# A recurrent cell's direction weights multiplied into its gate weights on chip, with the reciprocal degrees as broadcast rows and the biases as three extra products

### What does this kernel compute?

```
feat_in  = h @ W_in.T  + b_in
feat_out = h @ W_out.T + b_out
a_in  = seg_mean(feat_in[src], dst)     # sum over a node's edges / max(count, 1)
a_out = seg_mean(feat_out[dst], src)
a  = concat(a_in, a_out)                # 256 wide
gi = a @ w_ih.T + b_ih ;  gh = h @ w_hh.T + b_hh      # 384 wide: r, z, n
r = sigmoid(i_r + h_r) ; z = sigmoid(i_z + h_z) ; n = tanh(i_n + r * h_n)
h' = (1 - z) * n + z * h
```

### Which lines change?

- At the start, two bias columns are loaded in place of two broadcast bias rows. Behind the degree products PE multiplies each bias column with its half of `w_ih` (one output row of 384), turns `W_in` and `W_out`, and, once DVE has copied these, multiplies them with their halves of `w_ih`. DVE (`fuse_weights`) replaces `wih` by the products and writes the bias rows into three tiles `gate_bias`, each bias as a rounded row and a row with the rest, so four rows are not zero.
- The degrees `inv` and `has` are computed ahead of the 124 transposed pieces. PE turns them (two transposes ahead of piece 4), DVE copies them (behind piece 8), SP stores them in device memory (behind piece 16).
- In the cell, SP loads for each group the reciprocal degrees as rows broadcast to 128 partitions (two transfers of 256 KB) and the "has an edge" rows broadcast to 64 partitions each (two transfers of 128 KB), into two buffers. DVE multiplies the two sums by the broadcast rows straight into `aT` (two operations on 128x512). PE adds the biases by three products `gate_bias` times `has_wide`.
- Gone are the products with `W_in`, `W_out` (line 1333), the bias tiles (1019), the operation on each tile (1981), the turning (1340) and its copy (1027).

```
 PE   cell_rows(g)     # the 8 turning products of line 1326 stay
-         t_.matmul(PS[:, 1 + k, x * D:(x + 1) * D], agg, W(name), ...)          # x 8
- PE   cell_turn(g)    # 8 transposes of a2
 PE   cell_gates(g)
+         pe.wait_ge(s[f"cell_in{g % 2}"], 64 * (g // 2 + 1))
+         for x, at in enumerate((4, 5, 6)):
+             t_.matmul(PS[:, at, 0:w], gate_bias[x], has_wide[:, g % 2, 0:w], start=(at == 6), stop=False)
- ACT  c_.activation(hb[:, t, x, :], V(name), ACT.Copy, scale=has[...])           # x 8
- ACT  cell_turned(g): c_.activation(aT[g % 2][:, k, 0:w * P], PS[:, 1 + k, 0:w * P], ACT.Copy)
 DVE  cell_rows(g)
-         v_.scalar_tensor_tensor(a2[:, t, x, :], PS[...], inv[...], hb[...], ALU.mult, ALU.add)   # x 8
+         dve.wait_ge(s[f"cell_in{g % 2}"], 64 * (g // 2 + 1))
+         need(dve, "gru_gates", 3 * (g - 1))
+         for k, sums in enumerate((AT[:, GW * g * P:GW * g * P + w], AR(AT1(GW * g), w))):
+             v_.tensor_tensor(aT[g % 2][:, k, 0:w], sums, inv_wide[g % 2][:, k, 0:w], ALU.mult)
 SP   behind the 124 pieces, for g in range(GROUPS)
+         need(sp, "gru_aT", 2 * (g - 1)); need(sp, "gru_gates", 3 * (g - 1))
+         for k in range(2):
+             sp.dma_start(inv_wide[g % 2][:, k, 0:w], rows_d[0, k, lo:lo + w].partition_broadcast(P))
+             sp.dma_start(has_wide[64 * k:64 * k + 64, g % 2, 0:w].bitcast(f32), rows_d[1, k, lo:lo + w].partition_broadcast(64))
 DVE  ahead of the first widening (conv(0, 0))
+    def fuse_weights():
+        dve.wait_ge(s["early_products"], 2)
+        link(v_.tensor_copy(Wt[:, 2:4, :], PS[:, 4, 0:2 * D].rearrange("p (k f) -> p k f", f=D)))
+        dve.sem_inc(s["early_ready"])
+        link(v_.memset(n_bias[:, :].bitcast(f32), 0.0))
+        dve.wait_ge(s["early_products"], 3)
+        link(v_.memset(rz_bias[:, :, :].bitcast(f32), 0.0))
+        for k in range(2):
+            link(v_.tensor_copy(wih[:, k, :], PS[:, 4 + 3 * k, 0:3 * D]))
+            for x in range(3):
+                term = PS[0:1, 5 + k, x * D:(x + 1) * D]
+                high, low = (gate_bias[x][64 * k + 32 * y:64 * k + 32 * y + 1] for y in range(2))
+                link(v_.tensor_copy(high, term))
+                link(v_.tensor_tensor(low, term, high.bitcast(f32), ALU.subtract))
 SP   behind transposed piece 16
+         sp.wait_ge(s["early_ready"], 4)
+         sp.dma_start(rows_d[x].rearrange("k (b p) -> (k b) p", p=P), degree_rows[:, P * x:P * x + P])   # x 2
```

More of the change, by code:

```diff
@@ L186, in gnn_kernel @@
         GROUPS = -(-NB // GW)
-        a2, hb = (AR(1024 * t, 1024).rearrange("p (k x f) -> p k x f", k=2, x=GW) for t in range(2))
+        inv_wide = [AR(1024 * t, 1024).rearrange("p (k n) -> p k n", k=2) for t in range(2)]
+        has_wide = rounded("has_wide", [P, 2, 512], 34688)
+        degree_rows = AR(39360, 2 * P)[0:2 * NB]
         aT = [AR(2048 + 1024 * t, 1024).rearrange("p (k n) -> p k n", k=2) for t in range(2)]
@@ L586, in _ @@
                              count_d[c, :, lo * CK:hi * CK], transpose=True).then_inc(s[f"piece_in{m % 4}"], 16)
+                if m == ROWS_AT + 12:
+                    sp.wait_ge(s["early_ready"], 4)
+                    for x in range(2):
+                        sp.dma_start(rows_d[x].rearrange("k (b p) -> (k b) p", p=P), degree_rows[:, P * x:P * x + P])\
+                          .then_inc(s["rows_stored"], 16)
+            sp.wait_ge(s["rows_stored"], 32)
+            sp.wait_ge(s["piece_used"], 3 * SLOTS + 2 * len(LOADS))
+            for g in range(GROUPS):
+                lo, w = GW * g * P, min(GW, NB - GW * g) * P
+                need(sp, "gru_aT", 2 * (g - 1))
+                need(sp, "gru_gates", 3 * (g - 1))
+                for k in range(2):
+                    sp.dma_start(inv_wide[g % 2][:, k, 0:w], rows_d[0, k, lo:lo + w].partition_broadcast(P))\
+                      .then_inc(s[f"cell_in{g % 2}"], 16)
+                    sp.dma_start(has_wide[64 * k:64 * k + 64, g % 2, 0:w].bitcast(f32),
+                                 rows_d[1, k, lo:lo + w].partition_broadcast(64)).then_inc(s[f"cell_in{g % 2}"], 16)
             sp.wait_ge(s["segs_stored"], 64)
@@ L1301, in _ @@
                 first_load, last_load = m % PER_V < 2, m % PER_V >= PER_V - 2
+                if m == ROWS_AT:
+                    pe.wait_ge(s["early_ready"], 3)
+                    for x, v_rows in enumerate((inv, has)):
+                        last = t_.transpose(PS[0:2 * NB, 6, P * x:P * x + P], v_rows[:, :, :].rearrange("p t b -> p (t b)"), ident[:, :])
+                    last.then_inc(s["early_products"], 1)
+                if m == PER_V:
+                    pe.wait_ge(s["early_ready"], 4)
                 for h in range(2):
@@ L1353, in cell_gates @@
                     for at, lo in ((4, 0), (6, 2 * D), (5, D)):
-                        last = t_.matmul(PS[:, at, 0:w], wih[:, k, lo:lo + D], aT[g % 2][:, k, 0:w], start=(at == 6 and k == 0),
+                        last = t_.matmul(PS[:, at, 0:w], wih[:, k, lo:lo + D], aT[g % 2][:, k, 0:w], start=False,
                                          stop=(k == 1))
@@ L1959, in _ @@
             sums_of(2)
+            for t, count in ((0, deg[:, :]), (1, cnt_out[:, :])):
+                link(v_.tensor_scalar(has[:, t, :], count, 1.0, None, ALU.min))
+                link(v_.tensor_scalar(stat[:, 2, :], count, 1.0, None, ALU.max))
+                link(v_.reciprocal(inv[:, t, :], stat[:, 2, :]))
+            dve.sem_inc(s["early_ready"])
             for m, (v, c, s_) in enumerate(LOADS):
@@ L1965, in _ @@
                 v_.tensor_copy(TC[:, (2 * m + 1) % 4, 0:hi - lo, :], turned[m % 4][:, 0:hi - lo, 1, :]).then_inc(s["conv_v"], 1)
-            for t, count in ((0, deg[:, :]), (1, cnt_out[:, :])):
-                link(v_.tensor_scalar(has[:, t, :], count, 1.0, None, ALU.min))
-                link(v_.tensor_scalar(stat[:, 2, :], count, 1.0, None, ALU.max))
-                link(v_.reciprocal(inv[:, t, :], stat[:, 2, :]))
+                if m == ROWS_AT + 4:
+                    dve.wait_ge(s["early_products"], 4)
+                    link(v_.tensor_copy(degree_rows, PS[0:2 * NB, 6, 0:2 * P]))
+                    dve.sem_inc(s["early_ready"])
             dve.wait_ge(s["strip_out"], QUADS + 1)
```

85 lines of the change are left out of this document (36 added, 49 removed).

### What did one profiled run look like?

The page is one execution under the profiler, slowest core; times in us unless marked ns, Lnnn a source line. Parts: engine busy times, 40 slices in busy tenths (PEclk is TensorE's granted clock), DMA queues, the critical chain, the costliest instruction groups (busy, mean ns, idle before and its releaser), DMA issues.

```text
span 6948.5 us, 88258 instructions
## 1 busy us (share of the span) xinstructions
PE 5364.8 (77%) x33473; PEld 4148.3 (60%) x33473; DVE 5325.4 (77%) x7393; ACT 2096.0 (30%) x3331; POOL 3230.4 (46%) x3274
## 2 busy tenths in 40 slices
PE   6999989999998887377777777774377777777773
PEld 5999978788786664245555555553255555555552
DVE  7999974788882345588888888877588888888876
ACT  3555544545564443111111111122011111111111
POOL 1222100000000001777777777764777777777763
PEclk9999999999999998699998888887688888888885
DMA  4332367777889960345454454551354454544552
GB/s 149 125 135 121 138 242 253 240 265 240 294 283 228 228 134 29 83 127 128 114 129 120 123 128 114 129 141 43 71 128 119 124 129 114 129 125 117 129 133 78
DMA packets 1103585, 1021.21 MB, mean 147 GB/s; under 512 B 467159, under 2 KB 957805, under 8 KB 1098966
## 3 DMA queue, kind: packets, MB, share of 16 engines
q1 hardware_dynamic: 998246, 790.99, 39.3%
q0 software_dynamic: 104976, 225.47, 13.4%
HBM read 569.77 MB, written 346.75 MB: 132 GB/s over the span
## 4 chain that ended last, share of the span: by engine, by line
POOL 42%; issue 14%; PE 4%; DVE 3%; ACT 0%; DMA 0%; SPq 0%; POOLq 0%; DVEq 0%; ACTq 0%
POOL arena L865 39%; POOL arena L873 2%; PE PS L1354 1%; POOL segment_terms L846 1%; PE PS L1432 1%; PE PS L1445 0%; PE PS L1491 0%; PE PS L1350 0%; POOL arena L851 0%; PE PS L1333 0%; DVE arena L2199 0%; DVE arena L2200 0%; DVE arena L2296 0%; DVE arena L2295 0%; DVE arena L2287 0%
## 5 line engine op out<-in xcount | busy, mean ns | idle before, releaser
L865 POOL DMA_INDIRECT arena<-table,arena x2944 | 2789.3, 947 | 897.2 <-issue 897.2
L2095 DVE TENSOR_TENSOR arena<-shift,PS 128x1664 bf16<-128x1664 bf16 (+1 forms) x768 | 1319.5, 1778 | 3.3
L1078 ACT ACTIVATE arena<-PS 128x396 f32<-128x396 f32 (+1 forms) x1078 | 526.0, 490 | 1944.0 <-PE PS L1432 1937.5
L1222 PE MATMUL PS<-count_pieces,node_halves 128*128 128x512 f32 (+1 forms) x4704 | 1084.5, 388 | 34.9 <-ACT count_pieces L935 25.2
L1445 PE MATMUL PS<-X,arena 128*128 128x396 bf16 x5952 | 1038.8, 331 | 0.0
L1222 PEld LDWEIGHTS PS<-count_pieces,node_halves 128*128 128x128 f32 x4704 | 858.0, 189 | 206.2 <-issue 23.1
L1432 PE MATMUL PS<-arena 128*128 128x132 f32 x6272 | 945.9, 317 | 2.6 <-DVE arena L2081 2.6
L1432 PEld LDWEIGHTS PS<-arena 128*128 128x128 f32 x6272 | 908.3, 224 | 47.8 <-issue 2.8
L1410 PE MATMUL PS<-ident,arena 128*32 128x128 f32 x392 | 100.8, 410 | 1015.3 <-DMA arena<-table,arena 1015.3
L1161 PE MATMUL PS<-arena 128*128 128x49 bf16 x7936 | 804.4, 278 | 24.4 <-DVE arena L1663 22.0
L1445 PEld LDWEIGHTS PS<-X,arena 128*128 128x128 bf16 x5952 | 570.5, 97 | 419.0 <-issue 4.7
(11 more groups left out here) (373 smaller groups left out, 4914.5 us busy)
## 6 DMA issues: line engine op xcount, KB each, us to landing
arena<-counts SPq DMA_DIRECT2D x315, 896.0 KB, 4.8
segment_sums<-arena SPq DMA_DIRECT2D x96, 2176.0 KB, 10.9
counts<-arena SPq DMA_DIRECT2D x31, 3136.0 KB, 9.4
arena<-table,arena POOLq DMA_INDIRECT x2944
vec<-edge_rows SPq DMA_DIRECT2D x192, 64.0 KB
arena<-counts SPq DMA_DIRECT2D x21, 448.0 KB, 3.4
table<-arena SPq DMA_DIRECT2D x2, 3332.0 KB, 14.4
arena<-table SPq DMA_DIRECT2D x2, 3332.0 KB, 15.3
```

The costliest lines, as they stand in the source:

```text
L865: g_.indirect_dma_start(out=ring[n % RING][:, i, :], out_offset=None, in_=table_d[j][:, :], in_offset=bass.IndirectOffsetOnAxis(ap=other[: ...
L1078: c_.activation(out_rows[:, g:g + width, 0:SW], PS[:, 4 + m % 2, 0:width * SW].rearrange("p (t f) -> p t f", f=SW), ACT.Copy)\
L1222: last = t_.matmul(PS[:, 2 + g % 2, 0:w].rearrange("p (u r) -> p u r", r=CK), X2[:, blk, t, :], PC[:, n % 3, 0:units(g), b, :], start=(blk ...
L2095: last = v_.tensor_tensor(spots[t][:, lo:hi, :], block_at[:, t, :].unsqueeze(1).broadcast_to([P, hi - lo, P]), PS[:, 3, P + lo:P + hi].uns ...
```

### How long did it take before?

| | us |
|---|---|
| median of 3 runs | 6963.87 |
| lowest and highest run | 6958.94, 6974.56 |
| the profiled execution, its own time | 6950.34 |
| its span in the trace | 6948.5 |
| PE, DVE busy in the span | 5364.8 (77%), 5325.4 (77%) |
| POOL, ACT busy in the span | 3230.4 (46%), 2096.0 (30%) |

### Faster or slower?

Faster: a run takes 0.54% less time than it did.

| | before | after |
|---|---|---|
| median (runs) | 6964.0 us (6) | 6929.0 us (6) |
| lowest and highest run | 6958.9, 6974.6 | 6926.1, 6931.5 |
| ratio after to before, its 95% interval | | 0.9946, 0.9935 to 0.9957 |
| the profiled execution: own time, span | 6950.3, 6948.5 | 6931.5, 6929.7 |

35 us faster by the medians, 38 by the ratio, between 30 and 45 by its interval; the prediction had 38 us and 6926.

A forecast was written before the change was run, and what follows sets the result against it. The prediction took the cell to be on the path to the end, with PE setting its pace. Cell -40.2, weights +1.5, stores +0.9 gave -37.8, say -38: median 6926 us, range 6912 to 6936, chance 0.76.

The forecast's parts named there:

- A full group: One group of the cell on PE's path: 0.5 + 1.0 + 2.58 + 0.65 + 5.16 = 9.9 us, 3.2 less than 13.1.
- The loads: SP's four loads per cell group: 0.4 issue + 4.0 transfer + 2.0 landing = 6.4 us, hidden, with 2.2 to spare.
- D: Time from release to landing of a cell group's loads; taken as 6.4 us, costing nothing up to 8.6.
- The rule for D beyond 8.6: In the cell, the period of a group becomes (D + 11.2) / 2, reaching the old 13.1 us at D = 15.0.
- The start: Start of the cell to the end of the first gates: 13.5 us against 17.7 before, 4.2 less.
- fuse_weights: DVE's 17 operations ahead of the first widening: 7.6 us against a 6.5 us wait; cost taken as 1.5, bounds 0 and 3.
- Degrees early: Six DVE operations, 2.0 us, moved ahead of the first transposed piece; cost 0, at most 2.
- The two stores: SP's stores of the degree rows among the 124 pieces: 2 x 0.43 = 0.9 us more, bounds 0 and 2.
- (1): Rival: the cell's loads come somewhat late, D from 8.6 to 15; 6947 us if strictly one after the other; chance 0.11.
- (2): Rival: slower, as broadcasts of one row by all partitions in the cell are slow in themselves; 7091 us; chance 0.05.
- (3): Rival: gain given back or cut by a lasting low clock or early parts at 3 + 2 + 2; about 6955 us; chance 0.06.
- (4): Rival: the change does not shorten the path, since the cell ran beside something longer; chance 0.02.

The follow-up runs named there:

- The order alone: Kernel before with only its order changed: PE turns the next group's aggregates between the w_ih halves, ACT copies them ahead of the sigmoids; 6942.1 us, ratio 0.9975.
- experiment 2: Changed kernel without its three bias products per group, loads kept; period 9.06 us, cell 120.3 us, 8.9 shorter.
- two_loads: Changed kernel with two loads per group in place of four, same bytes; period 10.6 us in the mean, cell 9.6 us longer.
- late_loads: Changed kernel with each group's four loads held back until the new state of the group before last is done; mean period 12.2 us, cell 154.7 us.
- rounded_gates: Changed kernel with both operands of the w_ih products stored rounded; 6889.6 us in one run, cell 99.4 us.

### Why was the prediction right, point by point?

- **What bounds the kernel**: that the cell is on the path to the end, microsecond for microsecond. The order alone bears it out, whose 13.7 to 15.2 us in the cell of two profiles came back as 15.9 timed (10 to 24 by the interval); experiment 2 shows that PE sets the pace inside the cell. (Of the three lines named as edited, 1350 is not; the argument does not need it.)
- **A full group**, 9.9 predicted, 9.75 measured: 0.44 (0.5), 0.85 (1.0), 2.62 (2.58), 0.70 (0.65), 5.15 (5.16). The two that were high were lengths of rows that include a wait or the end of the pipeline.
- **The loads**: D 6.4 predicted, 6.2 measured. The transfer keeps the DMA engines 3.6 us busy (0.325 of the 11 us from 2586, in which one group's loads run), 4.0 was taken from the eight loads at the start of the fourth layer; the upper ends of 12 and 49 were far off. The sum is nearer than its terms, which is luck: the bytes move from 2587.5 to 2592.5, 5 us and not 4.0, and 1.2 us are left for issue and landing, not 2.4. Nor was the stretch at 2830, from which the 4.0 came, quiet: POOL's gathers moved 0.56 MB beside it, 25.5% of the engines' time. The rule for D beyond 8.6 held in two_loads (10.3 against 10.6); its 11.2 us from the landing to the end of the gates measure 11.5 there (2613.4 to 2624.9), so with the period of 9.75 a D of 8.0, not 8.6, is the most that is hidden, by estimate, and 1.8 us were to spare, not 2.2. The rule holds only for a release that does not itself wait for DVE, which the prediction left unsaid and late_loads showed; in rounded_gates another ring sets the pace.
- **The start**, 13.5 predicted, 14.6 measured: 3.6 up to `w_hh`, 4.4 for it, 1.4 for the bias products, 5.2. I had the bias products at full clock and half of `w_hh`; the granted clock was 0.64 over these 9.5 us. The end made up for it: from the first to the twelfth gates 106.9 (107.7), tail 7.7 (7.9).
- **`fuse_weights`**, +1.5 predicted: the first product is 1.6 later in the mean (8.4 in six profiles against 6.8 in three). The sum was 8.9 us and not 7.6, nearly all of the excess in the round trip through PE, whose four products took 2.9 us. Against a cover of 6.6 (in the trace of before the piece lands 5.0 us after its load) that is 2.3; the first product loses less, because it had waited for ACT's widening too, as the prediction allowed for.
- **Degrees early**, 0 predicted: right for the degree operations, 2.0 us late at the first widening and nothing at the third.
- **The two stores**, +0.9 predicted: not seen either way. The stage was 5.6 us longer in the mean, of which no run could assign any part to them.
- **The sum**: -40.1 + 1.6 = -38.5 is shown. The mean of the profiles has 5.6 more in the stage of the transposing loads and 1.7 more between first product and first transposing load (1159.1 against 1157.4), which would leave 31; the two timings, 35.0 and 40.6, hold both. So the change was right in its mechanism, and that the first median came within 3 us of the forecast is partly luck: the 7 us by which the two early stages of the new kernels are longer in the profiles have 0.9 in the sum and no cause that the runs show. The 13.5 us by which the profiled run of before lay under its median were its chance, as the prediction took them, but the profiled run of after had no such chance, and the 6912 given for it was off by 19 (6931.5). The lower end of the change, -44, does not follow from the bounds named: start (1.3 either way), weights and stores together give -41.5 to -33.9.
- **The rivals**: none came. (1) and (2) needed D above 8.6 and 15.0, it was 6.2; (3) had its low clock, but for the first group only, and its early parts at 8.9 us in the mean of the profiles (1.6 + 1.7 + 5.6), above the 7 it allowed for, of which 1.6 are shown to be the change's; (4) is refuted by the timings, in which the cell's gain came back.

### What carries over to other kernels?

A wait on the chain is worth its length less the work that its engine does in its shadow: here 2.3 us of waiting hid 1.3 of PE's work and were worth 1.0, 1.4 with the small gaps beside them, and the larger part of the gain was work taken off the engine that sets the pace. For a load that is awaited in order, draw the ring from its release round to the next release; whether one group or two lie in the ring decides if a late load costs half of its delay or all. And a stage whose length varies by 10 us from kernel to kernel can't be blamed on an edit from one pair of traces: take the edit out of the stage and look again.

### What did the runs show of the hardware?

- A load with an outermost axis of two kept 0.12 of the DMA engines busy at 47 GB/s, while the same bytes as two loads of 64 partitions ran with the others at 0.66 and 146 GB/s:

```profile
2587.00:2592.50 5.50, 5.50 (x21) 3.16 (x20) 2.78 (x5) 1.46 (x3) 0.00 (x0) 1.00 0.66 146
```

- A product of 128x128 with 512 columns took 0.86 us on plain f32 operands (5.15 for six) and 0.23 on rounded ones (0.70 for three): nearly four times.
- One-row operations on DVE, 1x128, take 0.28 us each and 0.31 from start to start with `link`, as long as 128x128; the twelve come to 3.8 us in the changed kernel.
- The granted clock in the first group of the changed cell, behind 3.4 us in which PE had nothing to do, was 0.64 over 9.5 us, between its two levels and nearer to 1.2 GHz. Over the first 9.5 us of the cell it was 0.82 in the profile of before and 0.65 in that of the order alone, whose algebra is the old one: the low clock is not the new algebra's doing. The three products of `w_hh` (six records) took 4.4 us in it and 2.6 at full clock.
